# Feed-forward pieces cut to two products and spread at 1.8 units a step, with the score products sent in two pairs

**Profile.** One profiled execution on the slowest core, in us unless ns is written; L12 is line 12 of the kernel. 1 busy time (PEld: TensorE's weight loads), 2 busy tenths in 40 slices (PEclk: granted clock), 3 DMA queues, 4 the chain that ended last, 5 costly groups with the idle time before them and its releaser, 6 DMA issues.

```text
span 2147.4 us, 43147 instructions; the slowest of 8 cores (2128.9 to 2147.4 us)
## 1 busy us (share of the span) xinstructions
PE 1791.5 (83%) x15432; PEld 906.9 (42%) x15432; DVE 1202.7 (56%) x1938; ACT 1327.0 (62%) x1398; POOL 382.7 (18%) x427
## 2 busy tenths in 40 slices
PE   2787775999877778889898989988898899869997
PEld 1332222454444434444444444444444444434443
DVE  4646577587767655454425555542454554336774
ACT  3544455888887666677787667778676677721110
POOL 1014454244335200001011011001111010010000
PEclk8899898555555888999869999995899999869999
DMA  9969886577999320423410413423123422302224
GB/s 183 194 163 260 242 247 204 170 236 234 276 282 295 122 66 26 121 67 95 124 38 26 124 55 95 124 77 86 26 62 88 124 70 80 124 1 89 89 89 147
DMA packets 107776, 280.15 MB, mean 130 GB/s; under 512 B 11825, under 2 KB 40754, under 8 KB 99122
## 3 DMA queue, kind: packets, MB, share of 16 engines
q1 hardware_dynamic: 71682, 149.46, 24.3%
q0 software_dynamic: 35888, 127.93, 21.8%
HBM read 271.00 MB, written 25.23 MB: 138 GB/s over the span
## 4 chain that ended last, share of the span: by engine, by line
PE 50%; DVE 15%; DMA 13%; issue 11%; ACT 5%; POOL 4%; DVEq 1%; another core or an unknown queue 1%; SPq 0%; ACTq 0%; POOLq 0%
PE pvz L823 9%; PE pm L837 8%; PE pv L837 8%; PE pb L803 6%; PE pm L851 5%; ACT eB L1012 3%; DMA qd<-qo 3%; DMA wfp<-wd 3%; PE pb L837 3%; DMA wds<-wdq 2%; PE pb L809 2%; DMA wB<-wmod 2%; DVE nrm L1229 1%; POOL yr L634 1%; PE pv L851 1%
## 5 line engine op out<-in xcount | busy, mean ns | idle before, releaser
L1010 ACT ACTIVATE eA<-pb,mneg 128x1024 bf16<-128x1024 f32 x512 | 570.6, 1115 | 363.9 <-PE pb L804 355.9
L1012 ACT ACTIVATE eB<-pb,mneg 128x1024 bf16<-128x1024 f32 x512 | 566.9, 1107 | 15.2 <-PE pb L810 15.0
L823 PEld LDWEIGHTS pvz<-vv,eA 128*128 128x128 bf16 x4096 | 208.1, 110 | 217.5 <-issue 164.9
L823 PE MATMUL pvz<-vv,eA 128*128 128x65 bf16 x4096 | 252.0, 214 | 57.3 <-DVE nrm L1229 54.6
L803 PE MATMUL pb<-qq,kk 32*128 32x512 bf16 x512 | 238.1, 465 | 37.1 <-ACT eA L1010 10.5
L809 PE MATMUL pb<-qq,kk 32*128 32x512 bf16 x512 | 238.4, 466 | 35.4 <-ACT eB L1012 35.2
L823 PE MATMUL pvz<-vv,eB 128*128 128x65 bf16 x4096 | 253.5, 214 | 0.0
L810 PE MATMUL pb<-qq,kk 32*128 32x512 bf16 x512 | 242.4, 473 | 0.0
L804 PE MATMUL pb<-qq,kk 32*128 32x512 bf16 x512 | 241.9, 472 | 0.0
L622 POOL TENSOR_TENSOR dif<-nrm 128x256 f32<-128x256 f32 x64 | 62.0, 969 | 943.5 <-DVE nrm L1229 943.5
L823 PEld LDWEIGHTS pvz<-vv,eB 128*128 128x128 bf16 x4096 | 201.7, 112 | 0.0
(11 more groups left out here) (233 smaller groups left out, 2759.7 us busy)
## 6 DMA issues: line engine op xcount, KB each, us to landing
wds<-wdq SPq DMA_DIRECT2D x128, 512.0 KB, 4.3
wfp<-wd POOLq DMA_DIRECT2D x32, 1024.0 KB, 9.0
vv<-vd SPq DMA_DIRECT2D x64, 260.0 KB, 4.4
xt<-wg POOLq DMA_DIRECT2D x16, 1024.0 KB, 11.4
xt<-wu POOLq DMA_DIRECT2D x16, 1024.0 KB, 7.1
kk<-kd SPq DMA_DIRECT2D x128, 128.0 KB, 2.8
wfp<-wg POOLq DMA_DIRECT2D x16, 1024.0 KB, 7.0
wfp<-wu POOLq DMA_DIRECT2D x16, 1024.0 KB, 6.5
```

The source lines that it names most:

```text
L823: ins = t.matmul(pvz[:, o:o + VW], e[:, 512 * h + 128 * c:512 * h + 128 * (c + 1)], va, start=(j == 0 and h == 0 and c == 0), stop=(j == 7 ...
L1010: s_.activation(eA[s % 2][:], pb0[:], AF.Exp, scale=float(SCAL), bias=mneg[:, 2 * p:2 * p + 1]).then_inc(sm("exp_a"), 1)
L1012: s_.activation(eB[s % 2][:], pb1[:], AF.Exp, scale=float(SCAL), bias=mneg[:, 2 * p + 1:2 * p + 2]).then_inc(sm("exp_b"), 1)
```

**Starting point.**

- time, median of 3: 2144.92 us (2144.51 to 2151.89)
- profiled execution: time, span: 2148.5 us, 2147.4 us
- TensorE matmul busy: 1791.5 us, 83%
- ScalarE busy: 1327.0 us, 62%
- VectorE busy: 1202.7 us, 56%
- matmul busy, 1200 to 1400 us: 179.19 of 200 us, clock 0.98
- matmul busy, 1800 to 1900 us: 81.67 of 100 us, clock 0.79
- matmul busy, 1900 to 2000 us: 85.94 of 100 us, clock 0.90
- chain of waits, by engine: PE 50%, DVE 15%, DMA 13%, issue 11%, ACT 5%

**Computes.**

```python
h = layernorm(x) * (1 + ca) + sa
q, k = rope(h @ Wq) * hd ** -0.5, rope(h @ Wk)      # 32 heads of 32
v = h @ Wv                                          # 16 heads of 64
probs = softmax(einsum('bhqd,bhkd->bhqk', q, k)).reshape(b, 16, 2, s, s)
w = probs[:, :, 0] - lam * probs[:, :, 1]
attn = rms_norm(einsum('bhqk,bhkd->bhqd', w, v)) * subln_g * (1 - LAMBDA_INIT)
x = x + ga * (attn @ Wo)
h = layernorm(x) * (1 + cb) + sb
gate, up = silu(bitlinear(h, w_gate)), bitlinear(h, w_up)   # 1024 -> 4096
x = x + gb * bitlinear(gate * up, w_down)                   # 4096 -> 1024
```

**Patch.** The pieces of O, G, U and D become groups of two matmuls (0.5 units each) instead of four or eight; a transpose piece costs 0.45 units in place of 0.2 or 0.3. A step gets 1.8 units, with up to 0.4 unused units carried over, instead of at most 2.45; after the last step 2.0. For the first tile of a query block (t = 4, 8, 12) the first half of the down product of the tile before stands ahead of G and U in the stream. The bound under which a step sends its scores in two pairs with the pieces between goes from 1.5 to 3.0 units, which takes in every step.

```diff
-COST = {"O": 2.0, "G": 1.0, "U": 1.0, "D": 1.0, "AT": 0.3, "XT": 0.2, "PT": 0.2, "WS": 0.2}
-PARTS = {"G": 2, "U": 2, "D": 8}
-ROOM = 2.45
+COST = {"O": 0.5, "G": 0.5, "U": 0.5, "D": 0.5, "AT": 0.45, "XT": 0.45, "PT": 0.45, "WS": 0.2}
+PARTS = {"O": 4, "G": 4, "U": 4, "D": 16}
+RATE, RATE_END = 1.8, 2.0
...
+        downs = [[("D", t - 1, h, part) for part in range(16)] if t else [] for h in range(2)]
+        turn = [("XT", t + 1, h) for h in range(2)] if (t + 1) % 4 and t + 1 < NT else []
+        lag = t % 4 == 0 and 0 < t < NT
+        if lag:
+            stream += downs[0]
+            downs[0] = []
         if t < NT:
-            stream += [(kind, t, ib, half) for ib in range(NIB) for kind in "GU" for half in range(2)]
...
+            stream += [(kind, t, ib, part) for ib in range(NIB) for kind in "GU" for part in range(4)]
...
-        if used + COST[pick[0][0]] > ROOM or (pick[0][0] in "GUD" and used + COST[pick[0][0]] > 2.45):
-            s, used = s + 1, 0.0
+        if pick is None or COST[pick[0][0]] > room + 0.25:
+            s, room = s + 1, min(room, 0.4) + (RATE if s < NSTEP else RATE_END)
             continue
...
-            for kc in range(4 * half, 4 * half + 4):
+            for kc in range(2 * part, 2 * part + 2):
                 ins = t.matmul(b, xq[:, 128 * kc:128 * (kc + 1)], w[:, INNER * kc + 512 * ib:INNER * kc + 512 * (ib + 1)],
                                start=(kc == 0), stop=(kc == 7))
...
-                if sum(COST[k[0]] for k in todo) < 1.5:
+                if sum(COST[k[0]] for k in todo) < 3.0:
                     scores(s + 1, True, todo)
                     continue
                 scores(s + 1)
```

More of the change, by code:

```diff
@@ L154, in _schedule @@
     turns, sums = [("AT", dd) for dd in range(NQT * NDUO)], [("WS", 1)]
-    outs = [("O", t, h) for t in range(NT) for h in range(2)]
+    outs = [("O", t, h, part) for t in range(NT) for h in range(2) for part in range(4)]
     lead = [("XT", t, h) for t in range(0, NT, 4) for h in range(2)]
@@ L158, in _schedule @@
     for t in range(NT + 1):
-        if t < NT:
-            stream += [(kind, t, ib, half) for ib in range(NIB) for kind in "GU" for half in range(2)]
[L161 to L165, removed]
+        downs = [[("D", t - 1, h, part) for part in range(16)] if t else [] for h in range(2)]
[4 more added lines that the diff above has]
+            downs[0] = []
+        if t < NT:
+            stream += [(kind, t, ib, part) for ib in range(NIB) for kind in "GU" for part in range(4)]
+        first = downs[0] or downs[1][:4]
+        for h, key in enumerate(turn):
+            stream += first[h * len(first) // 2:(h + 1) * len(first) // 2] + [key]
+        if not turn:
+            stream += first
+        rest = downs[1][4:] if lag else downs[1]
         for q in range(8):
             stream += [("PT", t, q)] if t < NT else []
-            stream += downs[1][q:q + 1]
+            stream += rest[q * len(rest) // 8:(q + 1) * len(rest) // 8]
     def latest(*pairs):
@@ L183, in due @@
         if kind == "O":
-            if key[2]:
+            if key[2] or key[3]:
                 return 0
@@ L198, in due @@
         return 0
-    s, used = 0, 0.0
+    s, room = 0, RATE
     lines = (turns, sums, outs, lead, stream)
@@ L204, in _schedule @@
         pick = next((line for line in lines if ready(line)), None)
-        if pick is None:
-            s, used = s + 1, 0.0
-            continue
-        if used + COST[pick[0][0]] > ROOM or (pick[0][0] in "GUD" and used + COST[pick[0][0]] > 2.45):
-            s, used = s + 1, 0.0
+        if pick is None or COST[pick[0][0]] > room + 0.25:
+            s, room = s + 1, min(room, 0.4) + (RATE if s < NSTEP else RATE_END)
             continue
@@ L212, in _schedule @@
         fill.setdefault(s, []).append(key)
-        used += COST[key[0]]
+        room -= COST[key[0]]
         done[key[:3]] = s
@@ L541, in wd_step @@
             p = q - NWD
-            return part_at[("D", p // 8, p % 8 // 4, 2 * (p % 4) + 1)] + 1
+            return part_at[("D", p // 8, p % 8 // 4, 4 * (p % 4) + 3)] + 1
         def moves(s):
@@ L828, in gate_up @@
         def gate_up(key):
-            kind, c, ib, half = key
-            b = take(key[:3]) if half == 0 else fb(key[:3])
-            if kind == "G" and half == 0 and ib == 0:
+            kind, c, ib, part = key
+            b = take(key[:3]) if part == 0 else fb(key[:3])
+            if kind == "G" and part == 0 and ib == 0:
                 if c == 0:
@@ L835, in gate_up @@
             w = wgr if kind == "G" else wur
-            for kc in range(4 * half, 4 * half + 4):
+            for kc in range(2 * part, 2 * part + 2):
                 ins = t.matmul(b, xq[:, 128 * kc:128 * (kc + 1)], w[:, INNER * kc + 512 * ib:INNER * kc + 512 * (ib + 1)],
                                start=(kc == 0), stop=(kc == 7))
-            if half:
+            if part == 3:
                 ins.then_inc(sm("g_mm" if kind == "G" else "u_mm"), 1)
@@ L844, in down @@
             b = take(key[:3]) if part == 0 else fb(key[:3])
-            q = 8 * c + 4 * h + part // 2
-            if part % 2 == 0:
+            q = 8 * c + 4 * h + part // 4
+            if part % 4 == 0:
                 t.wait_ge(sm(f"wd_in{q % NWD}"), 16 * (q // NWD + 1))
@@ L849, in down @@
                 t.wait_ge(sm("pt_set"), NIB * (c + 1))
-            for ic in range(4 * part, 4 * part + 4):
+            for ic in range(2 * part, 2 * part + 2):
                 ins = t.matmul(b, pT[c % 2][:, 128 * ic:128 * (ic + 1)], wds[q % NWD][:, 512 * (ic % 8):512 * (ic % 8 + 1)],
                                start=(ic == 0), stop=(ic == NIC - 1))
-            if part % 2:
+            if part % 4 == 3:
                 ins.then_inc(sm("wd_mm"), 1)
@@ L873, in piece @@
             elif kind == "O":
-                c, h = key[1], key[2]
-                b = take(key)
+                c, h, part = key[1], key[2], key[3]
+                b = take(key[:3]) if part == 0 else fb(key[:3])
                 t.wait_ge(sm("w_used"), 52)
                 t.wait_ge(sm("attn_set"), NDUO * (c // 4 + 1))
-                for kc in range(NCH):
+                for kc in range(2 * part, 2 * part + 2):
                     ins = t.matmul(b, attnq[kc][:, 128 * (c % 4):128 * (c % 4 + 1)],
                                    wob[:, 1024 * kc + 512 * h:1024 * kc + 512 * (h + 1)], start=(kc == 0), stop=(kc == 7))
-                ins.then_inc(sm("o_mm"), 1)
+                if part == 3:
+                    ins.then_inc(sm("o_mm"), 1)
             elif kind == "XT":
@@ L1026, in act_program @@
             for key in fill.get(s - 1, []):
-                if key[0] == "G" and key[3] == 1:
+                if key[0] == "G" and key[3] == 3:
                     tangent(key[1], key[2])
@@ L1381, in evacuate @@
             kind = key[0]
-            if kind == "U" and key[3] == 1:
+            if kind == "U" and key[3] == 3:
                 product(key[1], key[2])
@@ L1385, in evacuate @@
                     scales_p(key[1])
-            elif kind == "D" and key[3] == 7:
+            elif kind == "D" and key[3] == 15:
                 residual2(key[1], key[2])
-            elif kind == "O":
+            elif kind == "O" and key[3] == 3:
                 residual1(key[1], key[2])
```

**Predicted.** TensorE was taken to bound steps with two units, ScalarE the lean ones. From 2145 us, about 90 us removed and 67 added (43 for split pairs, 24 for the G bank) gave about 2122 us, range 2065 to 2180 us.

**Effect.** Run time went up by 2.9%.

The changed kernel takes 2214.74 us (median of 4, 2202.10 to 2246.66) against 2146.57 us for the kernel before, which was run along with it. The ratio is 1.0287, with a 95% interval of 1.0248 to 1.0327, so it is about 62 us slower. That lies outside the range that was given. One of the four runs, 2246.66 us, showed a lower clock on one die and is not in the ratio.

A forecast was written before the change was run, and what follows sets the result against it.

The forecast's parts named there:

- The price of the split: Attention steps: sending scores as two pairs holds TensorE 0.48 us instead of 0.34; 0.14 us in some 310 steps, 43 us added.
- The bank: G tiles: the next G often waits for its bank behind a late tanh; 0.25 us for 96 tiles, 24 us added.
- the strongest way to the other side: Attention stage: each G tile waits 0.9 us instead of 0.25, 62 us on top, about 2184 us; no separate chance given.
- the gains: Attention steps and the hole after them: time removed by filling idle gaps and a better clock, together about 90 us.
- Lean steps: Steps with little work, some 20 in each of three blocks: TensorE idles about 0.9 us; 60 of them give 50 us.
- their clock: TensorE clock in the lean stretches, 0.78 in one of them: may give 10 us back.
- The second term: Full steps: pairs end ScalarE's 0.69 us idle, but TensorE has hardly any slack; 0.07 us for 250 steps, 15 us saved.
- the hole behind the last attention step: After the last attention step: down pieces put ahead of G fill some of the hole, 15 us saved.
- Two of the terms: Full steps' saving from separate pairs, 15 us, and the cost of sending scores in two pairs, 43 us.
- The bound: Attention steps: TensorE bounds those carrying two units, with hardly any slack in full steps; ScalarE bounds the lean ones.

**Why it became slower, and where the prediction failed.**

The kernel became 62 us slower because, in each attention step that carries feed-forward pieces, a pair of scores was moved behind them. With the pieces put behind both pairs, and nothing else altered, the changed kernel took 2095.8 us, 5.7% or 123 us less, which is 2.9% below the kernel before. The 123 us have two parts: the pairs no longer run side by side, and, as the pieces are also fine and spread, G tiles wait for their PSUM bank. They are twice the 62 us that the change gains elsewhere. A chain of runs divides the sum, in ratios to the kernel before (0.01 is 21.5 us):

| what changes | from, to (ratio to before) | us |
|---|---|---|
| spread, finer pieces, scores joined in full steps | 1 to 0.9958 | -9 |
| two pairs with waits of their own, side by side | 0.9958 to 0.9713 | -53 |
| pieces put between the pairs, tanh early enough | 0.9713 to 1.0052 | +73 |
| tanh back behind both exponentials | 1.0052 to 1.0287 | +50 |

The first line holds the whole new schedule: piece sizes, rate and order. The second and the fourth are one edit each. The third line compares two kernels that differ in the place of the pieces and of the tanh; it is read as the price of the place because TensorE waited nearly as long for VectorE's reads of `pr` in both (23.9 and 21.4 us of the same 1200). The intervals of the ratios are 0.3 to 0.7% to each side, so a line is sure to some 10 to 15 us; the -9 is barely clear of none. What falls to each term also depends on the order in which the parts are put in.

**The price of the split failed: 0.14 us a step was forecast, up to 0.42 is what TensorE pays.** The prediction read it from a lean step (one with few pieces or none), where the second pair followed the first at once and half overlapped it. With pieces between them nothing overlaps: each pair holds TensorE for 0.32 us, as long as all four together, and the run of eight wide matmuls (512 columns, full height) in front of the second pair ends 0.1 us later. A step with eight wide matmuls lasts 3.07 us with the pieces between the pairs and 2.65 with the pieces behind. Not every step pays that much: the forecast of 43 us stands against 73, which over some 340 steps is 0.21 us a step, because with the pieces behind, the second pair often has to wait for its exponential. In the kernel before, splitting every step and nothing else cost 55 us. The Trainium skill says in "TensorE: Matmul & The Clock Gate", under "Why this matters for your kernels", that matmuls in distinct row groups run concurrently and that a single one with a contraction of 32 takes as long as one of 128. By that rule, pairs sent apart lose the concurrency between them, and the trace agrees with 0.32 us for two as for four.

**The bank was seen but priced at half: 24 us forecast, 50 measured.** The mechanism was right. A tile finished in step s gets its tanh after both exponentials of step s + 1, and counted from the two schedules the next G tile starts in that very step 47 times of 84 in the changed kernel, 7 times before. That alone is not enough: TensorE's waits for VectorE's reads of `pr` (700 to 1900 us) were 58.7 us in the changed kernel, but 24.5 and 23.9 us with the same pieces behind all four scores or behind both pairs, and 21.8 us with the coarse pieces between the pairs, against 16.2 before. Only the kernel with both, fine pieces and their place between the pairs, met the long wait. The forecast of 0.25 us for each of 96 tiles should have been about 0.5. The case that was named as the strongest way to the other side, 0.9 us a tile, was too dark. Its end of 2184 us was passed all the same, because the price of the split was too small and the gains were too high.

**The gains were too high: 90 us forecast, 62 measured, and they came in another way.** Lean steps were given 50 us, their clock 10. Filling them, with the clock in it, brought 9 at most while the scores were sent together, because a joined step with six wide matmuls takes 2.81 us, the same as one with eight: the four scores wait for the second exponential and both exponentials for the scores. In the spread kernel with joined scores the four waited 72 us for the second exponential, 3.5 in the kernel before. The lean steps had been the fast ones: the 78 steps without a wide matmul had a median of 2.54 us in the kernel before, the 303 with eight one of 2.81. The second term, 15 us for ScalarE's gap of 0.69 us in full steps, was far too small once the work was spread: taking that loop away is worth 53 us there. The 15 us for the hole behind the last attention step did not come at all: from the last first-exponential to the end it is 256 us before, 260 after. The clock did rise, from 0.91 to 0.97 between 1000 and 1800 us, and TensorE was the busier for all that; what the clock is worth by itself was not measured.

Two of the terms belong to one edit and partly cancel. Sending the pairs apart with the pieces between, with bank waits as low as with joined scores, cost 20 us (-53 and +73, sure to some 10 to 15 us), where the forecast had 28 (43 less 15). Read in this way, most of the miss of some 85 us (a gain of 23 forecast, a loss of 62 measured) lies in the lean steps, their clock and the hole, 75 us forecast and 9 measured, and 26 us lie in the bank.

**The bound was named rightly, and then not held on to.** "TensorE has hardly any slack" was true. In the changed kernel ScalarE sat idle for 237 us of 800 before its second exponential, while a full step went from TensorE work to TensorE work without a wait. On such a path the overlap bought nothing, and what was added to a full step counted in most of some 340 steps.

What stays open: how the 50 us of the bank divide between waits of TensorE and what they set off (37 us of waits were seen to go), whether the early tanh would help the coarse pieces as well, which was not tried, and what the down pieces ahead of G do by themselves.

**What to carry to other kernels.**

Price small matmuls that run side by side as a group: here, with work put between them, each pair paid the 0.32 us of the whole group, and a step in which the pairs stood next to each other did not show it. Here two waits could be had without that price, by keeping the pairs adjacent and moving the pieces behind them, which made the kernel 2.9% faster than it was. When pieces are cut finer and spread over steps, follow each PSUM bank from its last write through its readers to its next write, because the distance that whole pieces kept by chance can be lost, as it was here.

**What the runs showed of the hardware.**

- Two pairs of 32-row matmuls of 512 columns, sent at once in different row groups, take TensorE 0.33 us; a single pair takes 0.32 us; a second pair that starts 0.16 us later ends 0.48 us after the first began.
- A run of eight wide matmuls takes 1.73 us before full-height value products and 1.84 us before a pair of 32-row scores, in steps without a wait and with wide matmuls 0.22 us apart in both. What makes the 0.1 us was not isolated.
- With the load spread evenly the granted clock was higher. Between 1000 and 1800 us it was 0.91 and 0.92 in the two kernels with the coarse schedule, and 0.97 or 0.98 in the four with the spread one. The kernel before had 0.78 in a stretch with lean steps (1400 to 1500 us), where TensorE kept waiting for the exponentials; there the changed kernel had 1.00. In the coarse kernel with every step split the low stretch came later, 0.74 at 1500 to 1600 us, where the changed kernel had 0.98. In the kernel before, eight G matmuls took 3.59 us at 1541 us, after TensorE had waited 0.67 us at 1536.65, 0.82 at 1537.86 and 0.36 at 1540.57, and 1.90 us at 1548 us; 0.45 and 0.22 us a matmul are the two levels, 1.2 and 2.4 GHz.
- Back-to-back exponentials of 1024 columns start 1.01 us apart (1128.86 and 1129.87 us in the kernel before) though each is recorded with 1.11 us.
